# Row sums of the adjacency on GpSimd and wide reciprocals on VectorE in an eight-core graph network kernel

## The chip, the cores and the metric

The kernel runs on the 8 cores of one Trainium2 chip, as one program on all of them, each core with its own two batches of sixteen. Nothing is exchanged between cores. The metric is the device time of the slowest core in microseconds. Engines are named as the profile names them: PE (TensorE), DVE (VectorE), ACT (ScalarE), POOL (GpSimd) and SP (the queue that issues the DMAs). A core's instructions run in order on each engine and wait for other engines by semaphores written out by hand.

## The reference, cut to what matters

Four layers on x (1024 rows of 256) with one adjacency matrix adj (1024 x 1024, random weights, zero where there is no edge). The change lies in layer 0, attention with 8 heads, and in what layer 1 takes from adj:

```
scores = einsum('bhid,bhjd->bhij', q, k) / sqrt(HD) + adj * W_e[h]
scores = where(adj != 0, scores, -inf)
attn = softmax(scores, axis=-1)
x = layernorm(x + (attn @ v) @ W_o.T)              # layer 0
d_out = sum(adj, axis=1); d_in = sum(adj, axis=2)  # layer 1
s_out = rsqrt(d_out); s_in = rsqrt(d_in)
A_norm = s_out[:, :, None] * adj * s_in[:, None, :]
```

The row sums of the change are d_in. The wide reciprocals are those of the softmax row sums, spread over the 32 columns of a head, by which the attention output is scaled.

## The kernel before

Each batch runs through attention, then layers 1 to 3, which are long products with the turned adjacency. The attention stage goes over 64 units: unit u is head u % 8 of row tile u // 8, a tile being 128 rows. Four units make a group (G = 4, 32 columns of the output each), 16 groups a batch. All engines walk through turns n; what an engine does in a turn is written out by hand, with lags between the steps:

- PE, turn n: scores of unit n (L1497, two products of 512 columns into a pair of PSUM banks, of which there are two pairs), then a part of a group's attention product (L1549, two turns of four, 32 small products each), then the eight transposes of the probabilities of unit n - 2 (L1568) into three banks in rotation, four to a half unit. After the second part of a group's attention product it transposes the wide reciprocals (L1555).
- DVE, turn n: one instruction of its own kind adds the masked edge weights to the scores of unit n, writes them to SBUF and takes the row maximum (L1144, a 128 x 1024 pass and a short read of the accumulator). Then it copies the half units of unit n - 2 that are its own from PSUM to SBUF (L1184). Once in four turns (n = 4g + 5) it takes the reciprocals of four row sums (L1191) and then, for the group before, multiplies the output with them (L1206).
- ACT, turn n: exponential of unit n - 1 with its row sum (L828), then its half units of unit n - 2 (L852). A string of sixteen letters says who copies each half unit of eight units. In turns n % 4 == 3 it also copies 512 columns of the adjacency into a tile that nobody reads, only for the accumulator, which gives half a row sum of a tile (L865, two per tile). Once in four turns it widens the four reciprocals to 128 columns (L871), and once it copies their transpose out of PSUM (L880).
- POOL: for each tile t three passes of 128 x 1024 over the adjacency (no_edge L680, below L687, above L694) write the edge weights for heads of either sign into one of two buffers. no_edge of tile t waits until the max of the tile two before is through, since it takes over its buffer. For batch 0, tile 0 is prepared first of all; tile 0 of batch 1 during layer 3 of batch 0. After the last tile degree_root takes the inverse roots of the row sums (L649 to L661), and later the layer norms' roots come.
- SP: each batch loads the adjacency rows pair by pair, and when a pair of tiles is used up the turned adjacency over the same place (load_adjT, L532). It waits for the POOL passes and for the ACT row sums of the pair. Behind it in the same queue are the loads of x (L523) and the next batch's x_turned (L526).

At the start of batch 0 DVE writes the stacked q for the first pair of tiles itself, twelve casts of 32 x 512 (L1425) and two of 32 x 1024 (L1429), and PE's first scores wait for them.

The order of copies and its neighbours before the change:

```
MOVERS = "ADADADADADADADAA"
row_inv_wide = sb("row_inv_wide", [P, P])
dropped = sb("dropped", [P, HALF], BF16)
```

Of the kernel before, what the change touches and what calls it, by code (L numbers as in the profile page):

```python
# [26 lines left out]
BF16 = mybir.dt.bfloat16  # L27
I32 = mybir.dt.int32
ALU = mybir.AluOpType
ACT = mybir.ActivationFunctionType  # L30
# [3 lines left out]
P = 128  # L34
# [20 lines left out]
def gnn_stack_kernel(nc: bass.Bass, x, x_turned, adj, adj_turned, W_qT, W_kT, W_vT, W_e, W_oT, L1_gamma, L1_beta,  # L55
                     L1_W_self, L1_W_neigh, L2_W_rel, L2_b_rel, L2_W_root, L2_gamma, L2_beta, L3_eps, L3_W1, L3_b1, L3_W2, L3_b2, out):
    B, N, D = x.shape
    H = W_e.shape[0]
    HD = D // H
    HID = L3_W1.shape[1]  # L60
    NT = N // P
# [25 lines left out]
    AV_LAG = LAG + G + 1  # L87
    OUT_LAG = AV_LAG + len(AV_STEPS)
    TURNS = AV_LAG + UNITS - G + len(AV_STEPS)
    SCALE = float(HD) ** -0.5  # L90
    TERMS = 3

# [10 lines left out]
    with ctx:  # L103
# [42 lines left out]
        ident = sb("ident", [P, P])  # L146
# [2 lines left out]

        neg_max = sb("neg_max", [P, UNITS])  # L150
        row_sum = sb("row_sum", [P, UNITS])
        row_inv = row_sum
        row_inv_wide = sb("row_inv_wide", [P, P])
        r_bc = sb("r_bc", [P, P])

        bn6 = sb("bn6", [P, NT, 6])
# [8 lines left out]
        d_part = sb("d_part", [P, 2, NT, NH])  # L165
# [3 lines left out]
        s_deg = sb("s_deg", [P, 2, NT])  # L169
        ns_out = sb("ns_out", [P, NT])  # L170

        dropped = sb("dropped", [P, HALF], BF16)

        x0_at = place[0]

# [102 lines left out]
        rinv_ps = bank[7][:, P:2 * P]  # L278
# [8 lines left out]
        def tally(name, per_batch, base=0):  # L287
            return Tally(sem(name), per_batch, base)

        MOVERS = "ADADADADADADADAA"

        def v_late(b):

# [11 lines left out]
        CONSTS = 3  # L306

        KINDS = (2, 2, 1, 1)

        def pieces(b, l):  # L310

# [42 lines left out]
        v_dve = tally("v_dve", 2)  # L354

        sided = tally("sided", 3 * NT)
        din_done = tally("din_done", NT * NH)
        scores = tally("scores", UNITS)
        logits = tally("logits", UNITS)
        probs = tally("probs", UNITS)  # L360
# [4 lines left out]
        rinv_wide = tally("rinv_wide", GROUPS)  # L365
# [133 lines left out]
        def _(sp):  # L499
# [28 lines left out]
            def load_adjT(b, v, i):  # L528

                sp.wait_ge(sided.sem, sided.at(b, 3 * (2 * i + 2)))  # L530
                sp.wait_ge(din_done.sem, din_done.at(b, NH * (2 * i + 2)))
                sp.dma_start(rows(adjT_raw[v], i), adjT_t[b][:, 2 * i:2 * i + 2, :]).then_inc(adjT_in[i].sem, 16)  # L532

            def load_adj(b, v, i):
# [86 lines left out]
        def _(pool):  # L621
# [22 lines left out]
            def degree_root(b, kind):  # L644

                steps = deg_steps[kind]
                done = (din_done, adjT_hi_done)[kind]
                pool.wait_ge(done.sem, done.at(b, NT * NH))
# [12 lines left out]
                nc.gpsimd.tensor_tensor(s_deg[:, kind, :], degp[:, kind, :], deg0[:, kind, :], ALU.subtract)\  # L661
                    .then_inc(steps.sem, 1)
# [27 lines left out]
            def above(b, v, t):  # L690
# [3 lines left out]
                nc.gpsimd.tensor_tensor(sided_tile(b, t)[:, N:2 * N], adj_n[v][:, t, :], sided_tile(b, t)[:, N:2 * N],  # L694
                                        ALU.add).then_inc(sided.sem, 1)

            def batch(b, v, has_next):
                for t in range(1, NT):
                    for step in (no_edge, below, above):
                        step(b, v, t)  # L700
                    if b == 0 and t == 2:
                        pool.wait_ge(weights_in, 16 * WEIGHT_DMAS)
                        nc.gpsimd.tensor_tensor(w_ns[:, :, 1, :], w_ns[:, :, 1, :], w_ns[:, :, 0, :], ALU.add)\
                            .then_inc(consts, 1)
                degree_root(b, 0)
                for half in range(NH):
                    for kind in (1, 0):
# [65 lines left out]
        def _(act):  # L773
# [34 lines left out]
            def batch(b, v, has_next):  # L808
# [9 lines left out]
                for n in range(TURNS + 1):  # L818
# [24 lines left out]
                    if LAG <= n < UNITS + LAG:  # L843
# [4 lines left out]
                        for k in (2 * u, 2 * u + 1):  # L848
                            if moved_by("A", k):
# [2 lines left out]
                                nc.scalar.activation(pT[:, u % PT_SLOTS, k % 2 * TPH:(k % 2 + 1) * TPH, :],  # L852
                                                     pT_bank(k).rearrange("p (j i) -> p j i", j=TPH), ACT.Copy)\
                                    .then_inc(pT_act.sem, 1)
                    if n % TPH == 3 and n < UNITS:
                        t, half = n // H, n % H // TPH

                        if b == 0 and t == 0 and half == 0:
                            act.wait_ge(adj_first_in, 16)
                        elif (t % 2 == 0 or b == 0 and t == 1) and half == 0:  # L860
                            act.wait_ge(adj_in[t // 2].sem, adj_in[t // 2].at(b, 16))
                        if t >= 1 or half == 1:

                            act.wait_ge(din_done.sem, din_done.at(b, NH * t + half))
                        nc.scalar.activation(dropped, adj_n[v][:, t, half * HALF:(half + 1) * HALF], ACT.Copy,  # L865
                                             accum_out=d_part[:, 0, t, half:half + 1]).then_inc(din_done.sem, 1)
                    if n >= G + 2 and (n - G - 2) % G == 0 and (n - G - 2) // G < GROUPS:
                        g = (n - G - 2) // G

                        act.wait_ge(rinv_done.sem, rinv_done.at(b, g + 1))  # L870
                        nc.scalar.activation(row_inv_wide.rearrange("p (r d) -> p r d", r=G),  # L871
                                             row_inv[:, G * g:G * g + G].unsqueeze(2).to_broadcast([P, G, HD]), ACT.Copy)\
                            .then_inc(rinv_wide.sem, 1)
                    if 0 <= n - UNITS - LAG < EARLY_ADJT:
                        adjT_high(n - UNITS - LAG)
                    if n >= OUT_LAG and (n - OUT_LAG) % G == 0 and (n - OUT_LAG) // G < GROUPS:
# [157 lines left out]
        def _(dve):  # L1034
# [78 lines left out]
            def batch(b, v, has_next):  # L1113
# [41 lines left out]
                for n in range(TURNS + 1):  # L1155
# [31 lines left out]
                    if n >= G + 1 and (n - G - 1) % G == 0 and (n - G - 1) // G < GROUPS:  # L1187
                        g = (n - G - 1) // G

                        dve.wait_ge(probs.sem, probs.at(b, G * g + G))  # L1190
                        nc.vector.reciprocal(row_inv[:, G * g:G * g + G], row_sum[:, G * g:G * g + G])\  # L1191
                            .then_inc(rinv_done.sem, 1)
                    if n == UNITS + LAG:
                        dve.wait_ge(x_in.sem, x_in.at(b, 16))
# [243 lines left out]
        def _(pe):  # L1438
# [31 lines left out]
            def batch(b, v, has_next):  # L1470
# [53 lines left out]
                for n in range(LAG, TURNS):  # L1524
# [26 lines left out]
                                                 start=j == 0, stop=j == NT - 1)  # L1551
                    if 0 <= g < GROUPS and step == len(AV_STEPS) - 1:

                        pe.wait_ge(rinv_wide.sem, rinv_wide.at(b, g + 1))
                        nc.tensor.transpose(rinv_ps, row_inv_wide, ident).then_inc(av.sem, 1)  # L1555
                    if LAG <= n < UNITS + LAG:
                        u = n - LAG

# [230 lines left out]
```

## Time and profile before

| | |
|---|---|
| median of 3 runs | 578.45 us (578.36 to 597.09) |
| span of the profiled execution, core 5 | 578.0 us |
| spans of the eight cores | 571.0 to 578.0 us |
| PE busy | 556.1 us, 96% |
| DVE busy | 428.0 us, 74% |
| ACT busy | 382.1 us, 66% |
| POOL busy | 227.2 us, 39% |
| chain that ended last | PE 87%, ACT 5%, DVE 4% |
| attention stages in the profile | about 32 to 168 us and 307 to 444 us |

Busy times are unions of the spans in which an engine executes; matmuls are pipelined and their ends modelled. A timeline row gives start and duration of one instruction. The next one on the same engine often starts before the first has ended, so what an instruction takes from its engine is the step from start to start. The chain of waits follows the work that ended last backwards, at each step to what released it.

### The profile page before, as it was taken

To read this page: it belongs to the slowest core of one execution; us is meant where nothing else is said; L and a number is where in the kernel's file an instruction comes from. 1 tells how busy PE (TensorE), PEld (TensorE's weight loads), DVE (VectorE), ACT (ScalarE), POOL (GpSimd) and SP (SyncE) were. 2 spreads that over 40 slices of the span, in tenths; PEclk is the share of its full clock that TensorE was granted. 3 is DMA by queue.
4 is the path that set the end of the run, shared out by engine and by line. 5 is a ranking of instruction groups with operands and counts; after the bars stand their busy time and mean duration, and the time that the engine had idled before them with its cause. 6 is when DMAs were issued, how large, how long until landed. Compare 5 with 4: busy or idle time off the path is not lost.

```text
span 578.0 us, 13202 instructions; the slowest of 8 cores (571.0 to 578.0 us)
## 1 busy us (share of the span) xinstructions
PE 556.1 (96%) x5116; PEld 464.9 (80%) x5116; DVE 428.0 (74%) x899; ACT 382.1 (66%) x800; POOL 227.2 (39%) x185
## 2 busy tenths in 40 slices
PE   6969999999999999999999999999999999999995
PEld 5847888888874999988898778888887489899885
DVE  4679999999959676563377999999996867546175
ACT  3569999999967544040356999999996764201152
POOL 0546545554045245000372944545504624501042
PEclk8989999999999999999999999999999999999999
DMA  6678211301240000000577312130222000000002
GB/s 194 147 197 264 59 72 39 95 7 70 75 146 2 1 2 1 1 1 0 117 188 247 116 45 87 28 103 2 75 74 75 0 1 2 1 1 1 1 1 74
DMA packets 20306, 37.73 MB, mean 65 GB/s; under 512 B 4432, under 2 KB 11344, under 8 KB 20240
## 3 DMA queue, kind: packets, MB, share of 16 engines
q1 hardware_dynamic: 20240, 36.85, 22.2%
q8 instruction: 41, 0.67, 0.5%
q14 instruction: 25, 0.20, 0.1%
HBM read 24.39 MB, written 2.10 MB: 46 GB/s over the span
## 4 chain that ended last, share of the span: by engine, by line
PE 87%; ACT 5%; DVE 4%; issue 2%; DMA 1%; POOL 0%; DVEq 0%; SPq 0%; POOLq 0%; ACTq 0%
PE psum L1568 19%; PE psum L1441 12%; PE psum L1442 12%; PE psum L1443 12%; PE psum L1497 10%; PE psum L1549 10%; PE psum L1605 2%; PE psum L1630 2%; PE psum L1646 2%; PE psum L1465 2%; ACT row L828 2%; PE psum L1511 2%; PE psum L1555 1%; ACT xn L887 1%; DMA xT<-in_x_turned_dram 1%
## 5 line engine op out<-in xcount | busy, mean ns | idle before, releaser
L1144 DVE CUSTOM_DVE_ANT_0 row<-psum,adj_sided,we_neg 128x1024 f32<-128x1024 f32 x120 | 153.1, 1276 | 2.8 <-PE psum L1497 1.7
L828 ACT ACTIVATE row<-row,neg_max 128x1024 f32<-128x1024 f32 x128 | 147.0, 1148 | 5.6 <-DVE neg_max L1144 4.5
L1568 PE MATMUL psum<-ident,row 128*128 128x128 f32 x1024 | 136.2, 276 | 2.3 <-ACT pT L852 1.0
L1568 PEld LDWEIGHTS psum<-ident,row 128*128 128x128 f32 x1024 | 114.3, 141 | 22.0 <-ACT row L828 7.5
L1497 PE MATMUL psum<-ks,qs 96*128 96x512 f32 x256 | 91.3, 438 | 4.3 <-issue 3.2
L680 POOL TENSOR_SCALAR adj_sided<-adj_n 128x1024 f32<-128x1024 f32 x15 | 54.6, 3642 | 99.4 <-DVE neg_max L1144 75.3
L852 ACT ACTIVATE pT<-psum 128x512 f32<-128x512 f32 x144 | 83.0, 589 | 1.2 <-PE psum L1568 0.9
L1184 DVE COPY pT<-psum 128x512 f32<-128x512 f32 x112 | 77.0, 687 | 8.2 <-PE psum L1568 7.2
L1441 PE MATMUL psum<-z_lo,adjT_hi 128*128 128x256 f32 x256 | 74.4, 291 | 0.0
L633 POOL TENSOR_TENSOR rstd<-var_e,nhalf 128x4 f32<-128x4 f32 (+2 forms) x26 | 27.1, 1046 | 120.1 <-DVE minus_mean L1110 73.2
L1443 PE MATMUL psum<-z_hi,adjT_lo 128*128 128x256 f32 x256 | 72.4, 283 | 0.0
L1442 PE MATMUL psum<-z_hi,adjT_hi 128*128 128x256 f32 x256 | 72.4, 283 | 0.0
L1549 PEld LDWEIGHTS psum<-pT,v_sb 128*32 128x32 f32 x2048 | 52.2, 109 | 22.1 <-issue 22.1
L1549 PE MATMUL psum<-pT,v_sb 128*32 128x128 f32 x2048 | 68.8, 276 | 0.0
L1441 PEld LDWEIGHTS psum<-z_lo,adjT_hi 128*128 128x128 f32 x256 | 49.1, 192 | 0.8 <-issue 0.5
L1442 PEld LDWEIGHTS psum<-z_hi,adjT_hi 128*128 128x128 f32 x256 | 49.1, 192 | 0.6 <-issue 0.5
L1443 PEld LDWEIGHTS psum<-z_hi,adjT_lo 128*128 128x128 f32 x256 | 49.1, 192 | 0.0
L1497 PEld LDWEIGHTS psum<-ks,qs 96*128 96x128 f32 x256 | 39.2, 191 | 5.5 <-issue 4.7
L687 POOL TENSOR_TENSOR adj_sided<-adj_n,adj_sided 128x1024 f32<-128x1024 f32 x15 | 35.8, 2387 | 1.3
L694 POOL TENSOR_TENSOR adj_sided<-adj_n,adj_sided 128x1024 f32<-128x1024 f32 x15 | 35.8, 2389 | 1.2
L757 POOL TENSOR_TENSOR cur<-cur,b_bc 128x256 f32<-128x256 f32 x16 | 13.9, 906 | 45.5 <-PE psum L1443 45.5
L1605 PE MATMUL psum<-w_ns,nT 128*128 128x512 f32 x64 | 28.7, 596 | 0.9 <-ACT nT L900 0.9
(173 smaller groups left out, 992.7 us busy)
## 6 DMA issues: line engine op xcount, KB each, us to landing
adjT_raw<-in_adj_turned_dram SPq DMA_DIRECT2D x8, 1024.0 KB, 5.2
adj_n<-in_adj_dram SPq DMA_DIRECT2D x7, 1024.0 KB, 7.7
ks<-k_hi SPq DMA_DIRECT2D x27, 128.0 KB, 2.6
qs<-q_hi SPq DMA_DIRECT2D x52, 64.0 KB, 2.4
x<-in_x_dram SPq DMA_DIRECT2D x2, 1024.0 KB, 5.3
ks<-k_lo SPq DMA_DIRECT2D x13, 128.0 KB, 2.7
qs<-q_lo SPq DMA_DIRECT2D x26, 64.0 KB, 2.4
out_dram<-y_out SPq DMA_DIRECT2D x3, 512.0 KB, 5.9
```

The source lines that it names most:

```text
L680: nc.gpsimd.tensor_scalar(sided_tile(b, t)[:, N:2 * N], adj_n[v][:, t, :], 0.0, -MASKED, ALU.is_equal, ALU.mult).then_inc(sided.sem, 1)
L828: nc.scalar.activation(row[:, u % ROW_SLOTS, :], row[:, u % ROW_SLOTS, :], ACT.Exp, scale=-1.0, bias=neg_max[:, u:u + 1], accum_out=row_su ...
L852: nc.scalar.activation(pT[:, u % PT_SLOTS, k % 2 * TPH:(k % 2 + 1) * TPH, :], pT_bank(k).rearrange("p (j i) -> p j i", j=TPH), ACT.Copy)\
L1144: nc.vector.tensor_tensor_reduce(row[:, n % ROW_SLOTS, :], score_pair(n), tile, we_neg[:, h:h + 1], 3e38, ALU.add, ALU.min, neg_max[:, n:n ...
L1184: nc.vector.tensor_copy(pT[:, u % PT_SLOTS, k % 2 * TPH:(k % 2 + 1) * TPH, :], pT_bank(k).rearrange("p (j i) -> p j i", j=TPH))\
L1441: nc.tensor.matmul(dst, lhs_hi, rhs_lo, start=start, stop=False)
L1442: nc.tensor.matmul(dst, lhs_hi, rhs_hi, start=False, stop=False)
L1443: return nc.tensor.matmul(dst, lhs_lo, rhs_hi, start=False, stop=stop)
L1497: last = nc.tensor.matmul(score_bank(n, half), qs[v][0:TERMS * HD, pair % 2, slot(h), t % 2 * P:(t % 2 + 1) * P], ks[0:TERMS * HD, half, s ...
L1549: nc.tensor.matmul(out_ps[HD * r:HD * (r + 1), :], v_sb[:, j, h * HD:(h + 1) * HD], pT[:, u % PT_SLOTS, j, :], start=j == 0, stop=j == NT - 1)
L1568: last = nc.tensor.transpose(pT_bank(k)[:, i * P:(i + 1) * P], row[:, u % ROW_SLOTS, j * P:(j + 1) * P], ident)
L1605: last = nc.tensor.matmul(bank[ZS_BANK[t]], nT[:, c, t * P:(t + 1) * P], w_ns[:, c, :, :].rearrange("p a d -> p (a d)"), start=c == 0, sto ...
```

## The change

Three edits, with what goes with them:

1. The row sums of the adjacency leave ACT. After the three passes of a tile POOL adds the right half of the tile's 1024 columns to the left half, in place, then again, six times, down to 16 partial sums a row (row_folds). Each addition waits for the one before. After the last tile three more (end_folds) take all tiles from 16 partial sums to 2, where degree_root goes on as before. SP's load of the turned adjacency waits for these additions in place of ACT's copies. The unread tile is gone.
2. The wide reciprocals are written by DVE in one instruction, from four row sums read 32 times each, in place of DVE's four reciprocals and ACT's widening. The tile has two buffers; from group 2 on DVE waits until PE is through with the group two before. PE waits for DVE's semaphore.
3. One more half unit of sixteen is copied by ACT and not by DVE: the second half of the fourth unit of eight.

```diff
-        MOVERS = "ADADADADADADADAA"
+        MOVERS = "ADADADAAADADADAA"
...
-                sp.wait_ge(din_done.sem, din_done.at(b, NH * (2 * i + 2)))
+                sp.wait_ge(din_steps.sem, din_steps.at(b, FOLDS * (2 * i + 2)))
...
+            def row_folds(b, v, t):
+
+                width = N
+                for i in range(FOLDS):
+                    width //= 2
+                    if i == 0:
+                        pool.wait_ge(sided.sem, sided.at(b, 3 * t + 3))
+                    else:
+                        pool.wait_ge(din_steps.sem, din_steps.at(b, FOLDS * t + i))
+                    dst = row_parts[:, t, :] if i == FOLDS - 1 else adj_n[v][:, t, 0:width]
+                    nc.gpsimd.tensor_tensor(dst, adj_n[v][:, t, 0:width], adj_n[v][:, t, width:2 * width], ALU.add)\
+                        .then_inc(din_steps.sem, 1)
+
+            def end_folds(b):
...
             def batch(b, v, has_next):
+                row_folds(b, v, 0)
                 for t in range(1, NT):
-                    for step in (no_edge, below, above):
+                    for step in (no_edge, below, above, row_folds):
                         step(b, v, t)
...
+                end_folds(b)
                 degree_root(b, 0)
...
-                    if n % TPH == 3 and n < UNITS:
...
-                        nc.scalar.activation(dropped, adj_n[v][:, t, half * HALF:(half + 1) * HALF], ACT.Copy,
-                                             accum_out=d_part[:, 0, t, half:half + 1]).then_inc(din_done.sem, 1)
-                    if n >= G + 2 and (n - G - 2) % G == 0 and (n - G - 2) // G < GROUPS:
-                        g = (n - G - 2) // G
-
-                        act.wait_ge(rinv_done.sem, rinv_done.at(b, g + 1))
-                        nc.scalar.activation(row_inv_wide.rearrange("p (r d) -> p r d", r=G),
-                                             row_inv[:, G * g:G * g + G].unsqueeze(2).to_broadcast([P, G, HD]), ACT.Copy)\
-                            .then_inc(rinv_wide.sem, 1)
...
                         dve.wait_ge(probs.sem, probs.at(b, G * g + G))
-                        nc.vector.reciprocal(row_inv[:, G * g:G * g + G], row_sum[:, G * g:G * g + G])\
+                        if g >= 2:
+
+                            dve.wait_ge(av.sem, av.at(b, g - 1))
+                        nc.vector.reciprocal(row_inv_wide[:, g % 2, :].rearrange("p (r d) -> p r d", r=G),
+                                             row_sum[:, G * g:G * g + G].unsqueeze(2).to_broadcast([P, G, HD]))\
                             .then_inc(rinv_done.sem, 1)
...
-                        pe.wait_ge(rinv_wide.sem, rinv_wide.at(b, g + 1))
-                        nc.tensor.transpose(rinv_ps, row_inv_wide, ident).then_inc(av.sem, 1)
+                        pe.wait_ge(rinv_done.sem, rinv_done.at(b, g + 1))
+                        nc.tensor.transpose(rinv_ps, row_inv_wide[:, g % 2, :], ident).then_inc(av.sem, 1)
```

## Rows read from the trace of the kernel before

**Rows 1.** Windows: us, busy us of PE, PEld, DVE, ACT, POOL; clock, DMA.
```profile
96.00:144.00 48.00, 48.00 (x657) 38.85 (x659) 45.41 (x86) 47.71 (x104) 25.21 (x9) 1.00 0.20 60
```

**Rows 2.** The chain in attention, starts of group products: start us, us, what.
```profile
104.31 1.01 PE psum L1549 x32
...
112.16 1.01 PE psum L1549 x32
...
119.95 1.01 PE psum L1549 x32
...
333.23 1.01 PE psum L1549 x32
...
427.50 1.01 PE psum L1549 x32
```

**Rows 3.** Timeline of ACT: start us, us, engine, line, operation, tiles, shapes, idle before.
```profile
102.19 0.61 ACT L852 ACTIVATE pT<-psum 128x512 f32<-128x512 f32 x1
102.67 0.33 ACT L871 ACTIVATE row_inv_wide<-row_sum 128x128 f32<-128x128 f32 x1
102.91 1.16 ACT L828 ACTIVATE row<-row,neg_max 128x1024 f32<-128x1024 f32 x1
...
104.53 0.62 ACT L865 ACTIVATE dropped<-adj_n 128x512 bf16<-128x512 f32 x1
```

**Rows 4.** Timeline of PE at the last transposes of batch 0.
```profile
160.96 1.14 PE L1568 MATMUL psum<-ident,row 128*128 128x128 f32 x8 [0.23 <-ACT row L828]
```

**Rows 5.** Timeline of DVE in the attention stage.
```profile
107.16 1.27 DVE L1144 CUSTOM_DVE_ANT_0 row<-psum,adj_sided,we_neg 128x1024 f32<-128x1024 f32 x1
108.36 0.08 DVE L1144 DVE_READ_ACCUMULATOR2_ANT neg_max<- 128x1 f32 x1
...
108.97 0.17 DVE L1191 RECIPROCAL row_sum<-row_sum 128x4 f32<-128x4 f32 x1
109.05 0.26 DVE L1206 TENSOR_TENSOR oT<-psum,r_bc 128x128 f32<-128x128 f32 x1
109.23 1.27 DVE L1144 CUSTOM_DVE_ANT_0 row<-psum,adj_sided,we_neg 128x1024 f32<-128x1024 f32 x1
```

**Rows 6.** Single lines: ns min/median/max, first and last start us, forms.
```profile
L1191 DVE RECIPROCAL row_sum<-row_sum x32: 166/170/175, 46.4 to 437.7; 128x4 f32<-128x4 f32 x32
L1055 DVE RECIPROCAL we_step<-we_step x1: 196/196/196, 4.9 to 4.9; 128x8 f32<-128x8 f32 x1
L1044 DVE TENSOR_SCALAR we_step<-we_step x1: 172/172/172, 3.9 to 3.9; 128x8 f32<-128x8 f32 x1
L703 POOL TENSOR_TENSOR w_ns<-w_ns x1: 1277/1277/1277, 58.3 to 58.3; 128x512 f32<-128x512 f32 x1
L757 POOL TENSOR_TENSOR cur<-cur,b_bc x16: 732/738/1195, 283.8 to 554.8; 128x256 f32<-128x256 f32 x16
```

**Rows 7.** Timeline of POOL in batch 1, tiles 2 and 3.
```profile
325.60 3.63 POOL L680 TENSOR_SCALAR adj_sided<-adj_n 128x1024 f32<-128x1024 f32 x1 [0.83 <-DVE neg_max L1144]
...
331.78 2.38 POOL L694 TENSOR_TENSOR adj_sided<-adj_n,adj_sided 128x1024 f32<-128x1024 f32 x1
341.46 3.64 POOL L680 TENSOR_SCALAR adj_sided<-adj_n 128x1024 f32<-128x1024 f32 x1 [7.30 <-DVE neg_max L1144]
```

**Rows 8.** Timeline of SP, the last load of the turned adjacency in batch 0.
```profile
159.85 0.37 SPq L532 DMA_DIRECT2D adjT_raw<-in_adj_turned_dram  x1
```

**Rows 9.** Timelines at the start: first two core 4, the others core 5.
```profile
19.78 2.36 POOL L694 TENSOR_TENSOR adj_sided_first<-adj_n,adj_sided_first 128x1024 f32<-128x1024 f32 x1
21.27 1.60 DVE L1425 CAST qs<-q_hi 32x512 fp32r<-32x512 f32 x2
22.85 0.19 POOL L768 TENSOR_SCALAR one_eps<-one_eps 128x1 f32<-128x1 f32 x1
25.52 0.86 DVE L1425 CAST qs<-q_hi 32x512 fp32r<-32x512 f32 x2
32.51 0.83 PE L1497 MATMUL psum<-ks,qs 96*128 96x512 f32 x2 [3.23 <-issue]
```

More of the change, by code:

```diff
@@ L89, in gnn_stack_kernel @@
     TURNS = AV_LAG + UNITS - G + len(AV_STEPS)
+    PARTS = 16
     SCALE = float(HD) ** -0.5
@@ L151, in gnn_stack_kernel @@
         row_sum = sb("row_sum", [P, UNITS])
-        row_inv = row_sum
-        row_inv_wide = sb("row_inv_wide", [P, P])
+        row_inv_wide = sb("row_inv_wide", [P, 2, P])
         r_bc = sb("r_bc", [P, P])
@@ L170, in gnn_stack_kernel @@
         ns_out = sb("ns_out", [P, NT])
-        dropped = sb("dropped", [P, HALF], BF16)
+        row_parts = sb("row_parts", [P, NT, PARTS])
         x0_at = place[0]
@@ L308, in gnn_stack_kernel @@
         KINDS = (2, 2, 1, 1)
+        FOLDS = (N // PARTS).bit_length() - 1
+        END_FOLDS = PARTS.bit_length() - 2
         def pieces(b, l):
@@ L356, in gnn_stack_kernel @@
         sided = tally("sided", 3 * NT)
-        din_done = tally("din_done", NT * NH)
+        din_steps = tally("din_steps", NT * FOLDS)
+        din_ends = tally("din_ends", END_FOLDS)
         scores = tally("scores", UNITS)
@@ L364, in gnn_stack_kernel @@
         rinv_done = tally("rinv_done", GROUPS)
-        rinv_wide = tally("rinv_wide", GROUPS)
         av = tally("av", GROUPS)
@@ L646, in degree_root @@
                 steps = deg_steps[kind]
-                done = (din_done, adjT_hi_done)[kind]
-                pool.wait_ge(done.sem, done.at(b, NT * NH))
+                if kind == 0:
+                    pool.wait_ge(din_ends.sem, din_ends.at(b, END_FOLDS))
+                else:
+                    pool.wait_ge(adjT_hi_done.sem, adjT_hi_done.at(b, NT * NH))
                 nc.gpsimd.tensor_tensor(deg[:, kind, :], d_part[:, kind, :, 0], d_part[:, kind, :, 1], ALU.add)\
@@ L695, in above @@
                                         ALU.add).then_inc(sided.sem, 1)
+            def row_folds(b, v, t):
[4 more added lines that the diff above has]
+                        pool.wait_ge(sided.sem, sided.at(b, 3 * t + 3))
+                    else:
+                        pool.wait_ge(din_steps.sem, din_steps.at(b, FOLDS * t + i))
[3 more added lines that the diff above has]
+            def end_folds(b):
+                width = PARTS
+                for i in range(END_FOLDS):
+                    width //= 2
+                    if i == 0:
+                        pool.wait_ge(din_steps.sem, din_steps.at(b, FOLDS * NT))
+                    else:
+                        pool.wait_ge(din_ends.sem, din_ends.at(b, i))
+                    dst = d_part[:, 0, :, :] if i == END_FOLDS - 1 else row_parts[:, :, 0:width]
+                    nc.gpsimd.tensor_tensor(dst, row_parts[:, :, 0:width], row_parts[:, :, width:2 * width], ALU.add)\
+                        .then_inc(din_ends.sem, 1)
             def batch(b, v, has_next):
+                row_folds(b, v, 0)
                 for t in range(1, NT):
-                    for step in (no_edge, below, above):
+                    for step in (no_edge, below, above, row_folds):
                         step(b, v, t)
@@ L854, in batch @@
                                     .then_inc(pT_act.sem, 1)
-                    if n % TPH == 3 and n < UNITS:
[L856 to L864, printed above, removed]
-                        nc.scalar.activation(dropped, adj_n[v][:, t, half * HALF:(half + 1) * HALF], ACT.Copy,
-                                             accum_out=d_part[:, 0, t, half:half + 1]).then_inc(din_done.sem, 1)
-                    if n >= G + 2 and (n - G - 2) % G == 0 and (n - G - 2) // G < GROUPS:
-                        g = (n - G - 2) // G
-                        act.wait_ge(rinv_done.sem, rinv_done.at(b, g + 1))
-                        nc.scalar.activation(row_inv_wide.rearrange("p (r d) -> p r d", r=G),
-                                             row_inv[:, G * g:G * g + G].unsqueeze(2).to_broadcast([P, G, HD]), ACT.Copy)\
-                            .then_inc(rinv_wide.sem, 1)
                     if 0 <= n - UNITS - LAG < EARLY_ADJT:
```

## The prediction, made before the result was known

> **What bounds the kernel now.** I read the page first, then the core list (all eight cores run the same program, 571.0 to 578.0 us; the profile is of the slowest), then the attention stage by windows, chain and timelines, because every line of the change lies there. The attention stage runs once per batch, twice in all, with 64 units (8 row tiles of 8 heads) each. In it two engines have no room left: in 48 us of batch 0 the PE is busy 48.00 us and ACT 47.71, DVE 45.41, POOL 25.21 [rows 1]. The reader is to see that full PE and full ACT are different claims, and that the chain decides between them. The chain is nearly all PE: in a group of four units it goes from one attention product to the same place four units on in 7.79 us where nothing disturbs it, and in 7.85 where ACT is late once [rows 2]. Batch 1, from 333.23 to 427.50, is 12 groups in 94.27 us, 7.86 each [rows 2]; the 7.85 and 7.79 of batch 0 average 7.82, so I take 7.84 for both. So ACT's fullness costs only the difference to 7.79, between 0.03 us a group (alternately 0.06 and nothing) and 0.07. That is the first thing the change can win, and its ceiling: PE's own work isn't touched.
>
> **ACT.** A timeline gives the step from start to start, which is what an instruction takes from its engine's time. On ACT a half-unit copy takes 102.67 - 102.19 = 0.48 us, the wide reciprocals 102.91 - 102.67 = 0.24, a row-sum copy 0.62 [rows 3]. In eight units the change removes 2 x 0.62 + 2 x 0.24 = 1.72 and adds one copy, 0.48: ACT does 1.24 us less in 15.7. Its late pieces go, and PE should run at its own 7.79. Worth about 0.05 x 31 groups = 1.5 us at most (two batches of some 15.5 groups between head and tail).
> At the last units of a batch the chain runs through ACT, a row-sum copy among it, and PE waits 0.23 us for the last exponential [rows 4]. PE itself is free 0.23 us earlier, so each batch gains 0.2 there and not the 0.62: 0.4 in all. At the start of batch 1 I allow 0.2 by the same reading.
>
> **DVE.** Per group of four units, steps of one timeline [rows 5]: the max with its read of the accumulator 1.20 (108.36 - 107.16), a half-unit copy 0.61, the reciprocal of four values 0.08, the o product 0.18. Before, eight units hold 8 x 1.20 + 7 x 0.61 + 2 x 0.08 + 2 x 0.18 = 14.4 us of 15.7. After, a group holds 4 x 1.20 + 3 x 0.61 + 0.18 + R = 6.81 + R, where R is the wide reciprocal of 128 values, which no row shows. DVE becomes the bound where R exceeds 7.79 - 6.81 = 0.98 us.
> What bounds R: if reciprocals went at the rate of a copy (0.61 us for 512 values), R would be about 0.2. But a reciprocal of 4 values lasts 170 ns and one of 8 lasts 196 [rows 6]; an ordinary instruction on 8 values lasts 172 [rows 6]. The 26 ns for 4 more values make 6.5 ns each: R = 0.08 + 124 x 0.0065 = 0.89 us. From above: the o product (128 values, step 0.18) and the copy (512 values, 0.61) lie on a line of 1.1 ns a value with a fixed part of 0.04 us [rows 5]; if the reciprocal's step of 0.08 had no more fixed than that, its 4 values took 0.04, 10.7 ns each, and R = 1.4. I take 0.89, the straight line through the two reciprocals there are: DVE then needs 7.70 of 7.79 us, 99%, as full as ACT was before, and that cost PE a few hundredths a group. I charge 0.01 to 0.02 for it, so 7.80 to 7.81: a gain of about 1.2 us over 31 groups instead of 1.5. The place of the long instruction is kind: it comes at the turn whose unit is now copied wholly by ACT, and the next two PE turns hold 2 x 1.0 us of attention product, so the next exponential isn't awaited yet. The o product behind it used to wait for ACT's copy of the reciprocals; that wait now lies under R. The new wait of DVE on the product two groups back has long been met. The PE's wait for the wide reciprocals moves from ACT to DVE, and they are there three PE turns before their transpose.
>
> **POOL and the row sums.** Each tile gets six dependent additions, of 512, 256, 128, 64, 32 and 16 values. 512 values last 1.277 us, 256 last 0.738 [rows 6]; their line (2.1 ns a value, 0.2 fixed) gives 0.47, 0.33, 0.27 and 0.23 for the others. With six gaps of 0.08 that is 3.8 us, and three more additions at the end 1.1. Cover: POOL is idle 7.30 us between tiles in the steady state [rows 7], so 3.8 is hidden; without that cover every us beyond 7.30 would be a us per tile, 14 times. The tight place is tile 2 of batch 1, with 0.83 us of idle time before it [rows 7]: it starts 3.0 us later and its three steps end at 331.78 + 2.38 + 3.0 = 337.2, while the max that needs it starts at about 341.4, when the next tile is released [rows 7]. Hidden. The degrees are ready some 15 us before the end of attention rather than after it; nobody waited for them.
> SP's loads of the turned adjacency now wait for POOL's additions instead of ACT's copies. The last one of batch 0 left at 159.85 [rows 8], when ACT's last row-sum copy was done; it will leave behind the x load, about 15 us earlier. It is 1 MB next to little other traffic and its reader comes after attention: nothing either way. Nothing else in SP's queue is held longer.
>
> **The one place where POOL costs something.** The additions of tile 0 of batch 0 start where the kernel waits for DVE's casts of q: on the profiled core POOL is through with its first work at 22.85 + 0.19 = 23.04, the casts begin at 25.52, and the first scores at 32.51 come directly behind their end [rows 9]. A pair of casts lasts 0.86 us there. On core 4, where POOL still ran an addition (19.78 + 2.36 = 22.14) when they began at 21.27, the pair lasted 1.60 us [rows 9]: these casts wait for a running POOL instruction. The six additions would run from 23.1 to 26.9, so about 1.4 us of them, cut into four pieces, fall among the casts. Lower bound 0.2 (only the piece that runs at 25.52), upper about 1.1 here and some 2 on cores where the casts start earlier after POOL. I take 0.8, added once, on the path.
> The Trainium skill, Advanced Engine Details and Errata, section VectorE Performance Modes, says that the second SBUF port of VectorE is shared with GpSimd, so that two-port instructions and GpSimd's block each other; the 1.60 against 0.86 agrees. The reciprocals of four, some of which ran under POOL additions, last 175 ns at most [rows 6], so I charge R nothing for this.
>
> **Sum.** Against the profiled span of 578.0: steady state -1.2, tails -0.4, head of batch 1 -0.2, casts +0.8: -1.0, so 577.0. The median of the runs, 578.45, lies 0.45 over that span, so 577.4.
>
> **Rivals.**
> 1. The wide reciprocal makes DVE the bound (the other side: slower). For it: instructions on few values hardly depend on their number, so the 170 ns of the 4-value reciprocal may be mostly floor and the true slope above 6.5 ns. Against it: it needs R over 0.98, 7.3 ns a value, and the only slope there is lies below. At 8.3 ns a value (4-value step 0.08 plus 124 x 0.0083) R = 1.11, a group takes 7.92 instead of 7.84, 31 x 0.08 = 2.5 us lost, with tails still a little better (-0.3), casts +0.8 and half a us for the wait chains of a full DVE: +3.5, so 582. It decides from R = 0.98 on; slower than before at all from about 1.01. The two reciprocals of the trace lie between, nearer to it than to one value a cycle.
> 2. The reciprocal is cheap (R under 0.6) and the casts lose next to nothing: -1.5 - 0.6 + 0.2, so 576.5. For it only that small instructions are poor witnesses; against it the 26 ns.
> 3. POOL comes late: its additions of few values cost twice the line, or are held up by DVE. It would need 7.3 us a tile instead of 3.8; then 14 tiles x the excess. At 8 us, +10: 588. Against it: POOL's durations hardly vary in the attention stage.
> 4. The casts lose 2 us or more on the slowest core while the rest goes as forecast: 579.
>
> **Chances.** Forecast 0.47 (576.8 to 578.2), rival 1 0.33 (580 to 583.5), rival 2 0.08, rival 3 0.03, rival 4 0.09. The range 575.8 to 583 leaves out the end of rival 1, rival 3 and the low end of rival 2. Only rival 3, or R at its upper bound of 1.4 (31 x 0.37, +11.5), comes near 2%, which is about what a measurement of this kernel can tell from no change: faster 0.01, same 0.96, slower 0.03.
>
> **What would show it.** R: the duration of the 128-value reciprocal; around 0.95 us is the forecast, 1.1 or more is rival 1, 0.3 rival 2. The chain's group: 7.80 against 7.92. In the windows of the attention stage ACT should fall to some 90% busy and DVE rise to about 99%, and PE waits for ACT's exponentials should go. POOL's six additions: 3.8 us, idle time left before a tile some 3.5. The casts: durations over 0.42 us while POOL adds, and the first scores 0.8 us later against the same core's start. The forecast is wrong if PE gets gaps that end with DVE's max or with DVE's half-unit copies.

## The result, and the profile after

The changed kernel is slightly slower: 580.45 us median of 20 runs against 578.33 of 20 runs before, a ratio of 1.0043 with a 95% interval from 1.0032 to 1.0054, so some 2.5 us more. (Some executions of either kernel fall into a second, slower state; ratios, intervals and profiles here are of the others, the medians are of all.) The forecast was 577.4, 1 us less than before; the range of 575.8 to 583.0 holds the value, but the sign was the other one. The profiled execution has spans of 574.0 to 577.8 us on the eight cores, the longest on core 2.

The windows of core 2 in the stretch of [rows 1] (us, busy us of PE, PEld, DVE, ACT, POOL, clock, DMA) and the chain at the first attention product of three groups of four units:

```profile
96.00:144.00 48.00, 47.89 (x636) 39.00 (x634) 47.17 (x81) 45.45 (x87) 37.38 (x34) 1.00 0.21 61
```

```profile
102.20 1.08 PE psum L1567 x32
...
110.10 1.08 PE psum L1567 x32
...
117.97 1.08 PE psum L1567 x32
```

DVE went from 45.41 to 47.17, ACT from 47.71 to 45.45, POOL from 25.21 to 37.38, much as the change says. But a group takes 7.90 and 7.87 us, where [rows 2] has 7.79 and 7.85. Over both batches nearly every group of the changed kernel takes 7.87, and before they alternate between 7.79 and 7.86: PE lost the better half of its groups instead of winning the worse half. Why, the DVE timeline shows, of core 2 ahead of the product at 110.10 (the last two rows are of ACT and PE in the same stretch):

```profile
107.02 0.69 DVE L1198 COPY pT<-psum 128x512 f32<-128x512 f32 x1 [0.17 <-PE psum L1586]
107.65 1.28 DVE L1158 CUSTOM_DVE_ANT_0 row<-psum,adj_sided,we_neg 128x1024 f32<-128x1024 f32 x1
108.86 0.08 DVE L1158 DVE_READ_ACCUMULATOR2_ANT neg_max<- 128x1 f32 x1
108.86 0.95 DVE L1208 RECIPROCAL row_inv_wide<-row_sum 128x128 f32<-128x128 f32 x1
109.73 0.23 DVE L1224 TENSOR_TENSOR oT<-psum,r_bc 128x128 f32<-128x128 f32 x1
...
109.16 0.29 ACT L894 ACTIVATE r_bc<-psum 128x128 f32<-128x128 f32 x1
...
109.35 0.71 PE L1515 MATMUL psum<-ks,qs 96*128 96x512 f32 x2
```

The o product ends at 109.96, and PE's next attention product starts at 110.10, 0.14 later: it writes the bank that the o product reads, and waits for it (o_norm). ACT's r_bc, for which the o product waits as well, was done at 109.16 + 0.29 = 109.45. In the kernel before, the copy ahead of the reciprocal and the o product of [rows 5], and PE's rows behind them, are (core 5, PE's scores and product last):

```profile
108.36 0.69 DVE L1184 COPY pT<-psum 128x512 f32<-128x512 f32 x1
...
108.94 0.71 PE L1497 MATMUL psum<-ks,qs 96*128 96x512 f32 x2
109.59 1.08 PE L1549 MATMUL psum<-pT,v_sb 128*32 128x128 f32 x32
```

From the end of the max to the o product it was 109.05 - 108.36 = 0.69 us, a copy and a short reciprocal, and now it is 109.73 - 108.86 = 0.87, the wide reciprocal. Then 0.28 us passed between the o product's end and PE's product, now 0.14. In that group PE was late through ACT; where it isn't (run 4 below), 0.22 us pass. If the signal takes the 0.14, the slack was 0.08 to 0.14, and of the 0.18 us more on the chain 0.04 to 0.10 are lost, once in every group: 7.87 is 0.08 above 7.79. PE's own rows agree: from the start of the last scores to the attention product it takes 110.10 - 109.35 = 0.75 us here and 0.72 in most groups of batch 0, against 109.59 - 108.94 = 0.65 before and 110.29 - 109.65 = 0.64 in run 4.

The wide reciprocal itself is what was forecast (DVE, the line's view: ns minimum, median, maximum), and so are POOL's additions and its idle time between tiles (timeline, idle time before in brackets):

```profile
L1208 DVE RECIPROCAL row_inv_wide<-row_sum x32: 941/947/949, 46.0 to 439.5; 128x128 f32<-128x128 f32 x32
```

```profile
105.90 3.36 POOL L712 TENSOR_TENSOR adj_n<-adj_n 128x512 f32<-128x512 f32 x5
109.35 0.22 POOL L712 TENSOR_TENSOR row_parts<-adj_n 128x16 f32<-128x16 f32 x1
113.11 3.63 POOL L685 TENSOR_SCALAR adj_sided<-adj_n 128x1024 f32<-128x1024 f32 x1 [3.55 <-DVE neg_max L1158]
```

The second loss is at the start. Core 1 has both the additions among the casts and PE's wait behind them:

```profile
23.53 3.58 POOL L712 TENSOR_TENSOR adj_n<-adj_n 128x512 f32<-128x512 f32 x5
23.99 1.95 DVE L1443 CAST qs<-q_hi 32x512 fp32r<-32x512 f32 x2
25.97 0.57 DVE L1443 CAST qs<-q_lo 32x512 fp32r<-32x512 f32 x1
...
32.23 1.19 PE L1515 MATMUL psum<-ks,qs 96*128 96x512 f32 x2 [4.49 <-issue]
```

The first pair takes 1.95 us, against 0.86 in [rows 9]; PE idles 4.49 us (3.23 in [rows 9]), and its first scores take 1.19 (0.83 there).

To lay the time out I take four stretches from each core's timeline and their medians over the eight cores: the 14 casts; from the first scores to the first attention product ("head"); from the first to the last attention product of batch 0 and of batch 1.

| kernel, us | casts | head | attention 0 | attention 1 |
|---|---|---|---|---|
| before | 6.77 | 14.47 | 120.17 | 120.58 |
| changed | 8.23 | 15.33 | 120.61 | 120.78 |

That is 1.5 for the casts, 0.9 for the head, 0.4 and 0.2 for attention. Attention's figures hide a gain: the last step of each stretch, with the wait of [rows 4] in it, fell from 6.98 to 6.70 and from 6.97 to 6.67 us, so the 14 groups ahead of it lost 0.7 and 0.5. What lies between the two attention stages and behind the second differs by 0.1 and 0.2. (That sum, 3.3, is over the 2.3 by which the median spans differ, since the casts also began half a us sooner on the median core.)

### The profile page after: what moved, and what is told of

It is laid out like the page before. It is cut to its first block, busy times and chain, and to the rows that moved or that the text cites. A ratio compares the mean times of both kernels' runs of the same rounds, so it can differ in the third digit from the quotient of the medians.

```text
span 577.8 us, 13201 instructions; the slowest of 8 cores (574.0 to 577.8 us)
## 1 busy us (share of the span) xinstructions
PE 557.1 (96%) x5116; PEld 468.2 (81%) x5116; DVE 439.7 (76%) x883; ACT 371.1 (64%) x720; POOL 282.1 (49%) x287
## 4 chain that ended last, share of the span: by engine, by line
PE 83%; DVE 4%; SPq 4%; ACT 3%; issue 2%; DMA 2%; POOL 0%; DVEq 0%; POOLq 0%; ACTq 0%
PE psum L1586 19%; PE psum L1567 11%; PE psum L1515 10%; PE psum L1460 10%; PE psum L1459 10%; PE psum L1461 10%; SPq L487 3%; PE psum L1623 2%; PE psum L1648 2%; PE psum L1664 2%; PE psum L1483 2%; PE psum L1529 2%; PE psum L1573 1%; ACT xn L901 1%; PE psum L1467 1%
## 5 line engine op out<-in xcount | busy, mean ns | idle before, releaser
L1586 PEld LDWEIGHTS psum<-ident,row 128*128 128x128 f32 x1024 | 116.2, 141 | 18.6 <-issue 6.2
L885 ACT ACTIVATE pT<-psum 128x512 f32<-128x512 f32 x160 | 91.3, 593 | 7.8 <-PE psum L1586 7.8
L1198 DVE COPY pT<-psum 128x512 f32<-128x512 f32 x96 | 66.0, 687 | 6.9 <-PE psum L1586 6.2
L712 POOL TENSOR_TENSOR adj_n<-adj_n 128x512 f32<-128x512 f32 (+4 forms) x80 | 49.0, 612 | 6.1
```

The lines of the kernel that those rows point to most:

```text
L712: nc.gpsimd.tensor_tensor(dst, adj_n[v][:, t, 0:width], adj_n[v][:, t, width:2 * width], ALU.add)\
L1198: nc.vector.tensor_copy(pT[:, u % PT_SLOTS, k % 2 * TPH:(k % 2 + 1) * TPH, :], pT_bank(k).rearrange("p (j i) -> p j i", j=TPH))\
L1586: last = nc.tensor.transpose(pT_bank(k)[:, i * P:(i + 1) * P], row[:, u % ROW_SLOTS, j * P:(j + 1) * P], ident)
```

## The experiments

**1. First sums later.** The changed kernel with the first tile's additions of batch 0 behind the three passes of tile 1, when the casts are over.

```diff
-                row_folds(b, v, 0)
+                if b > 0:
+                    row_folds(b, v, 0)
                 for t in range(1, NT):
...
+                    if b == 0 and t == 1:
+                        row_folds(b, v, 0)
+                    row_folds(b, v, t)
```

> The changed kernel, but POOL's six additions of tile 0 of batch 0 stand behind the three passes of tile 1, so none runs while DVE casts q at the start. Theory A (the casts wait for POOL, and the longer gap of PE ahead of the first scores lets its clock fall): the fourteen casts take 6.8 us again on cores where they began after POOL's first work, in place of 8.0 to 9.0, the stretch from first scores to first attention product falls from 15.3 to some 14.5, and the ratio to the kernel before goes from 1.0043 to about 1.000 (-2.3 us). Rival B (the casts are slow for another reason, or another stage takes up the time): the casts stay at 8 to 9 us and the ratio stays at 1.004.

Ratio 1.0019 [1.0008, 1.003]; the casts take 6.77 us again, on seven cores within 0.02, and attention stays at 120.60 and 120.78. So POOL's additions among the casts cost 1.4 us of the 2.5 (0.0024 of 578). The rest lies elsewhere. The head fell only to 14.92, with four cores still at 15.4 or more, so its 0.9 us isn't a matter of the casts alone.

**2 and 3. The o product ahead of the reciprocal,** on DVE, and on ACT the copy of the turned reciprocals (r_bc) ahead of the two half units; run 3 has the edit of run 1 too.

```diff
+ the block with oT (and its wait for r_bc_done) ahead of the block with reciprocal
+ the block with r_bc (ACT) ahead of the turn's half units
```

> The changed kernel with two instructions moved: DVE does the o product of the group before ahead of the wide reciprocal, and ACT copies the reciprocals' transpose ahead of its two half units in that turn. DVE and ACT do the same work. Theory C (PE's first attention product of a group waits for the o product, which stands behind the 0.86 us reciprocal): the four-unit group goes from 7.87 to 7.79 us, 31 x 0.08 = 2.3 us less, ratio about 1.000. Rival D (DVE is simply full at 98% busy, whatever the order): the group stays at 7.87 and the ratio at 1.004.

> Both moves at once. If A and C hold and add up: 1.0043 - 0.0040 - 0.0040 = 0.996, so some 2.1 us faster than the kernel before, which would make it the best version. If only one holds: 1.000. If neither: 1.004.

1.0044 [1.0025, 1.0063] and 1.0013 [1.0003, 1.0023]: nothing won. The group still takes 7.87, and PE's timeline shows that the lost time only moved:

```profile
116.44 1.12 PE L1586 MATMUL psum<-ident,row 128*128 128x128 f32 x8
117.31 0.71 PE L1515 MATMUL psum<-ks,qs 96*128 96x512 f32 x2
117.95 1.08 PE L1567 MATMUL psum<-pT,v_sb 128*32 128x128 f32 x32
```

The attention product now follows its scores after 0.64 us, as it does where nothing disturbs it, but the transposes ahead of them take 0.87 instead of 0.79. ACT's r_bc now stands in front of the half units whose banks these transposes want: its two copies start 0.20 us ahead of them (116.24 and 116.44), in the changed kernel 0.36 (108.20 and 108.56). That this is the wait is read from the order and these rows; no run tests it, and the moves on DVE and on ACT were not run one by one. At this point a full DVE (98% busy), which loses a little wherever the order puts it, looked the better theory.

**4. Row sums on POOL alone.** The kernel before with the first edit only: ACT widens, and DVE copies as many half units as before.

> The kernel before with the row sums moved to POOL and nothing else: ACT widens the reciprocals, DVE copies seven of sixteen half units. Theory A with C: ACT gets 1.24 us of air in eight units, the group goes to 7.79 as the o product isn't behind anything, so attention gains 1.2 to 1.5 us, and the start loses its 2.3 us as in the changed kernel: ratio 1.0015. If the loss of the changed kernel came from the reciprocals alone, this one would be faster than before: 0.997. If POOL's additions slowed DVE in the attention stage too: 1.004 or more.

0.999 [0.9978, 1.0001]. Attention takes 119.36 and 119.49 us, a group 7.79 (one in batch 1 7.93), although the casts cost 8.38:

```profile
97.29 1.01 PE psum L1572 x32
...
105.07 1.01 PE psum L1572 x32
...
112.86 1.01 PE psum L1572 x32
```

So ACT's relief is worth 0.8 + 1.1 = 1.9 us, of which 1.2 in the 28 groups and 0.7 in the last steps, and nothing on POOL takes it back in attention. Set on top of this kernel, the second and third edits together cost 1.25 us in batch 0 and 1.3 in batch 1: they give it all back and more. The timeline of the same core has the slack of the o product where nothing is late:

```profile
109.81 0.26 DVE L1229 TENSOR_TENSOR oT<-psum,r_bc 128x128 f32<-128x128 f32 x1
...
109.65 0.71 PE L1520 MATMUL psum<-ks,qs 96*128 96x512 f32 x2
110.29 0.42 PE L1572 MATMUL psum<-pT,v_sb 128*32 128x128 f32 x8
```

**5. Wide reciprocals and the half unit alone.** The kernel before with edits two and three, the row sums on ACT. One thing differs from the second edit: the wide tile has one buffer, so DVE also waits for PE's transpose of the group before.

> The kernel before with the second and third edit alone: DVE writes the wide reciprocals (one buffer, so from group 1 on it also waits for the transpose of the group before), one more half unit of sixteen copied by ACT; the row sums stay on ACT. Theory D (a nearly full DVE inside the loop costs each group about 0.08 us, whatever POOL does): DVE's demand is that of the changed kernel, so groups of 7.86 to 7.90 us, attention 0.4 us or more longer than before in each batch (before 120.2 and 120.6, changed kernel 120.6 and 120.8); ACT is as full as before too, so it may come out worse than the changed kernel's attention. The casts at the start keep 6.77 us. Ratio to before 1.001 to 1.004. Rival E (POOL's additions slow DVE's work in attention through what the two share): here there are none, so groups of 7.80 and a ratio of 0.998 or less.

1.0037 [1.0024, 1.0051]. The casts keep 6.78. Attention takes 121.9 us in both batches, 1.3 to 1.8 over before: groups of 7.87 to 7.94, now with ACT about as full as before (47.38 of 48 us) on top of the long reciprocal. The wait for the one buffer costs nothing where it was read: the reciprocal starts at 107.07, as the max ends. The loss is there without one addition on POOL; how much of it ACT causes and how much the reciprocal's place, this run doesn't part.

**6 and 7. Less work for DVE, in two places.** Run 1 with one more half unit of sixteen given to ACT: in the sixth unit of eight (run 6), or in the seventh (run 7), whose copy by DVE stands just ahead of the max and the wide reciprocal.

```diff
-        MOVERS = "ADADADAAADADADAA"
+        MOVERS = "ADADADAAADAAADAA"
...
+        MOVERS = "ADADADAAADADAAAA"
```

> The changed kernel with the first sums of batch 0 moved behind tile 1's passes (as in the run before) and a second half unit of sixteen taken from DVE by ACT (the second half of the sixth unit of eight). In eight units DVE does 0.61 us less, ACT 0.48 more: of 48 us of attention DVE should be busy 45.4 (from 47.2), ACT 46.9 (from 45.5). Theory D: the room on DVE is what was missing, so the group falls from 7.87 to 7.79 to 7.82 and attention to 119.4 to 119.9 in both batches, a ratio of 0.996 to 0.998. Rival C (the o product's place behind the long reciprocal is the cause): it stands where it stood, so the group stays at 7.87 and the ratio at 1.002.

> The changed kernel, first sums later, and one more half unit of sixteen taken from DVE by ACT, as in the run that relieved DVE, but another one: the second half of the seventh unit of eight, which is DVE's copy just ahead of the max and the wide reciprocal of every second group. Theory G (a chain sets the group: transposes on PE, DVE's copy of them, max, wide reciprocal, o product, next attention product; only what lies in that chain counts, not how full DVE is): every second group loses 0.61 us of its chain, so groups of 7.79 and 7.87 in turn or 7.79 throughout, attention 119.4 to 120.1 us in each batch against 120.6 and 121.2. Theory D (DVE's fullness): it has the same demand as the run that relieved DVE, so the same 121.2. Ratio by G 0.997 to 0.999, by D 1.003.

("The run before" in the first text is run 1.) Run 6: 1.0034 [1.002, 1.0049]. DVE is down to 45.31 of 48 us, as free as in the kernel before, and the group is 7.87 all the same (windows, and the chain's first products):

```profile
96.00:144.00 48.00, 47.92 (x646) 38.98 (x636) 45.31 (x80) 46.16 (x89) 36.54 (x34) 1.00 0.21 62
```

```profile
103.08 1.08 PE psum L1571 x32
...
110.95 1.08 PE psum L1571 x32
...
118.81 1.08 PE psum L1571 x32
```

So it isn't how full DVE is; that theory falls. Attention as a whole even takes 121.22 and 121.31 us, 0.6 and 0.5 more than in run 1: a few groups take up to 8.2, and the last steps 6.98 again; what makes them late stays open. Run 7 was to shorten the chain of every second group. Its ratio is 1.0096 [1.0078, 1.0114]: the untouched groups take 7.87, and those meant to win 8.20. DVE's timeline of one of these says why:

```profile
116.70 0.95 DVE L1212 RECIPROCAL row_inv_wide<-row_sum 128x128 f32<-128x128 f32 x1
117.94 0.29 DVE L1228 TENSOR_TENSOR oT<-psum,r_bc 128x128 f32<-128x128 f32 x1 [0.29 <-ACT r_bc L898]
```

The half units that ACT took over stand in its queue ahead of r_bc, and the o product waits for that. The chain to the o product has a branch over ACT, and I had priced only the one over DVE.

**8. The reciprocal one turn later.** Run 1 with the wide reciprocal at n = 4g + 6, behind the max that follows the o product, and the half units dealt out so that ACT copies both halves in that turn; each engine has as many as in the changed kernel.

```diff
-        MOVERS = "ADADADAAADADADAA"
+        MOVERS = "AAADADADAAADADAD"
...
-                    if n >= G + 1 and (n - G - 1) % G == 0 and (n - G - 1) // G < GROUPS:
-                        g = (n - G - 1) // G
+                    if n >= G + 2 and (n - G - 2) % G == 0 and (n - G - 2) // G < GROUPS:
+                        g = (n - G - 2) // G
```

> The changed kernel, first sums later, with DVE's wide reciprocals one turn later (behind the max that follows the o product of the group before, ahead of nothing that PE needs at once; their transpose on PE is two turns behind still) and the half units dealt out anew, as many for each engine, so that the turn of the reciprocal again has none for DVE. Demand on DVE is unchanged (47.2 of 48 us). Theory G: the reciprocal leaves the chain to the attention product, the group falls to 7.79 to 7.81, attention to 119.4 to 119.7 in each batch, ratio 0.9965. Theory D: DVE is as full as before, the group stays at 7.85 to 7.90, ratio 1.002.

0.997 [0.9959, 0.9981]. Windows, and two first products of the chain:

```profile
96.00:144.00 48.00, 48.00 (x664) 39.38 (x664) 47.44 (x84) 45.77 (x86) 38.36 (x35) 1.00 0.19 60
```

```profile
101.42 1.01 PE psum L1571 x32
...
109.22 1.01 PE psum L1571 x32
```

DVE is fuller than in the changed kernel, 47.44 of 48, and PE has its 7.80 and less; attention takes 119.46 and 119.70 us. The DVE timeline of the next group has what is now between the max and the o product:

```profile
115.78 0.08 DVE L1162 DVE_READ_ACCUMULATOR2_ANT neg_max<- 128x1 f32 x1
115.78 0.69 DVE L1202 COPY pT<-psum 128x512 f32<-128x512 f32 x1
116.38 0.28 DVE L1228 TENSOR_TENSOR oT<-psum,r_bc 128x128 f32<-128x128 f32 x1
116.58 1.28 DVE L1162 CUSTOM_DVE_ANT_0 row<-psum,adj_sided,we_neg 128x1024 f32<-128x1024 f32 x1
```

0.60 us instead of 0.87. The edit moves two things, the reciprocal out of this place and a copy into it, and no run parts them; but r_bc wasn't what the o product waited for in the changed kernel (ready at 109.45, used at 109.73). With run 4 (0.69 us there, 7.79 a group) and run 6 (a DVE with room, 7.87) this shows the cause of the loss in attention: not DVE's load, nor the reciprocal's length by itself, but that so long an instruction stands between the max and the o product. Runs 2 and 3 mark the limit: with the o product ahead of the reciprocal, and r_bc ahead of the half units, the same 0.08 us a group is lost in another place.

**9. Row sums on POOL alone, first ones later** (edits of runs 4 and 1).

> The kernel before with the first edit alone (row sums on POOL), and the first tile's sums of batch 0 moved behind tile 1's passes. Attention took 119.4 and 119.5 us with the first edit alone, and the move takes the casts at the start from 8.4 back to 6.8 us: about 1.5 us less than the run with the first edit alone (0.999), so 0.9965, if both effects add; 0.999 if the start is set by something else.

0.9966 [0.9952, 0.998], as expected: the effects add. Casts 6.77, attention 119.36 and 119.49. It beats before by 2 us, as run 8 does.

**10 and 11. A filled start.** 24 transposes of the identity into a bank nobody reads, on PE between v's last product and the first scores, added to run 9 (twice, for its interval) and to run 8.

```diff
             pe.wait_ge(qk_lo.sem, qk_lo.at(0, 8))
+            for _ in range(24):
+                nc.tensor.transpose(bank[7][:, 0:P], ident, ident)
             for b in range(B):
```

> The run before (row sums on POOL alone, first ones later) with 24 more transposes of the identity into a bank that nobody reads, on PE between the last product of v and the first scores, where PE otherwise idles 3.2 us while DVE casts q. Theory F (the idle time makes the granted clock fall, and the first scores and transposes run at half the clock): the clock stays at its full level there, the first scores take 0.8 us or less on all cores and the time from first scores to first attention product falls from 14.5 to 15.4 us to under 14; ratio 0.001 to 0.003 lower than the run before. Against it: ACT and DVE, not PE, set that head, or the clock falls for another reason: no difference, or 0.5 us slower if the fillers end late.

> The kernel with row sums on POOL alone, first ones later, and the filled start, again, for its interval: the earlier executions gave 573.6 and 574.7 us against 577.7 to 579.2 before, so a ratio of 0.991 to 0.994.

> The run before with the 24 transposes of the identity on PE while DVE casts q (as in the run with a filled start). If both effects add: first scores to first attention product 12.8 us, casts 6.8, attention as in the run before; some 1.5 to 2 us less than that run. With theory G this is the changed kernel made the best one: ratio 0.992 to 0.994. With D: 0.998 to 1.000.

The first set of run 10 gave no interval; the second gave 0.9938 [0.9924, 0.9951], and run 11 gave 0.9929 [0.9916, 0.9942], 573.89 us against 577.94. They are the two fastest kernels of this study (the run before, in the last text above, is run 8). The head falls from 15.37 us (run 9) and 14.48 (run 8) to 12.80. Core 2 by windows, in run 9 and in the second profile of run 10 (the number behind POOL's is PE's granted clock):

```profile
32.00:36.00 4.00, 4.00 (x11) 3.15 (x10) 1.90 (x3) 1.66 (x3) 0.00 (x0) 0.50 0.94 294
36.00:40.00 4.00, 3.50 (x18) 2.57 (x17) 2.93 (x5) 1.60 (x3) 3.68 (x2) 0.78 1.02 327
```

```profile
32.00:36.00 4.00, 3.22 (x20) 2.26 (x18) 3.72 (x8) 2.98 (x5) 3.51 (x1) 1.00 0.97 229
36.00:40.00 4.00, 2.97 (x23) 2.49 (x22) 3.90 (x8) 3.54 (x8) 3.84 (x3) 1.00 0.86 240
```

Without it PE idled 3.23 us and then ran at 0.50 of its clock, the lower of its two levels (1.2 GHz); with it the idle time is 0.50 us, and the level 2.4 GHz throughout. Not every core keeps it: on core 6 of the second profile the clock falls later (0.57 from 40 to 44 us), and its head takes 14.05. The clock, which nothing ahead of the prediction spoke of, holds up to 2.6 us of this kernel's head.

## Why the prediction was wrong, point by point

- **R, the wide reciprocal: right.** Forecast 0.89 us of DVE's time and a duration around 0.95; measured a step of 109.73 - 108.86 = 0.87 and 947 ns. With the 0.08 of [rows 5] for four values that is (0.87 - 0.08) / 124 = 6.4 ns a value.
- **"The place of the long instruction is kind": this step failed.** It asked only who waits for the exponential behind the reciprocal. The working did name the o product behind it, and said that its old wait "now lies under R", but not who waits for the o product: PE's next attention product. The rows for it were in the trace of before: 0.28 us between the o product's end and that product, of which 0.14 is the signal's own way by the changed kernel's rows. Against that stood R in place of a copy and a short reciprocal, 0.87 for 0.69. Forecast 7.80 to 7.81 a group, measured 7.87 (28 full groups, where the sum had 31). The term "steady state -1.2" came out at +1.2, the largest miss of the sum (the head missed by 0.9, the casts by 0.7), and run 8, which takes the reciprocal from that place and nothing else from DVE, gives 2.2 us back (120.60 + 120.78 against 119.46 + 119.70).
- **"99%, as full as ACT was before, and that cost PE a few hundredths a group": not so.** Run 8 has DVE at 98.8% and PE at 7.79 to 7.80; run 6 has it at 94% and PE at 7.87. What I took for the price of fullness is the price of a place. The same holds for reading ACT's 99% in [rows 1], though there the relief was real: run 4 gives 1.2 us in the groups, where I had counted 1.5 at most, and 0.7 in the last steps, where I had 0.4.
- **POOL's additions: right.** 3.7 us a tile (forecast 3.8), 3.3 to 3.6 idle before the next in batch 0's steady state (forecast 3.5), hidden in attention as run 4 shows.
- **The casts: the mechanism right, the size not.** Forecast 0.8; the stretch grew by 1.5 (median core), and run 1 gave back 1.4. My "about 1.4 us of them" counted the overlap on the profiled core, where the casts started 2.5 us after POOL was free; on core 1 of the changed kernel they start 0.4 after. On core 1 a pair stood for 1.95 us while five additions ran 3.58 us, hardly longer than the 3.36 they take in attention: DVE pays, POOL doesn't. The port shared by VectorE and GpSimd, of which the Trainium skill speaks (Advanced Engine Details and Errata, section VectorE Performance Modes), fits these rows.
- **The first scores after the casts: not in the forecast.** The head took 0.9 us more on the median core, and the first scores take 1.19 us on all eight cores, before on two. How much of it the change causes stays open: cores of one kernel fall at about 12.8, 14.0 to 14.5, or 15.4, the kernel before has seven below 14.6 and one at 15.37, run 1 has four at 15.4 or more with the casts as before. That the level comes from PE's idle time, and that it costs this much, is shown by runs 10 and 11.
- **Tails (-0.4): right, the head of batch 1 (-0.2): not.** The wait of [rows 4] has shrunk: from the first of the last 16 transposes to the next product it takes 1.97 us, before 2.24, and the last step of each stretch lost 0.3. But the head of batch 1 is the same (15.89 and 15.87), and the stretch up to batch 1 and the one behind it came out 0.1 and 0.2 us longer. The 0.2 us behind batch 1 stand in every run with the sums on POOL, 132.96 to 132.99, and not in run 5, 132.73; their cause stays open.
- **SP's loads: right.** The last load of the turned adjacency left at 144.92, directly behind x, and no stretch became shorter by it.

## What to carry to other kernels

When an instruction is lengthened or moved on a queue, write down for each instruction behind it who waits for its result, and subtract that slack, taken from the trace, from the added time; how busy the engine is says neither that it will cost nor that it won't. A relief for an engine is worth what the chain through it gives back, so an exchange between engines that puts a longer piece into the only chain with 0.1 us of slack can eat a relief of 2 us. In front of a stage that starts at once after a wait of PE, look at the granted clock of its first microseconds, and try to fill the wait.

## What the runs showed of the hardware that was not expected

- PE's clock: after 3.2 us of idle time on PE the head ran in part at 1.2 GHz on most cores (on core 2 of run 9 the granted clock is 0.50 for a whole 4 us window), and 24 transposes of 2.78 us in all, put into that idle time, kept it at 2.4 GHz there. In the three profiles with the filling 20 of 24 cores have a head of 12.8 us and four one of 14.05. In the eight without it and with the casts undisturbed 6 of 64 cores have 12.8, 29 have 14.0 to 14.5 and 29 have 15.4 to 15.6.
- A wide reciprocal goes at 6.4 ns a value, some six times the 1.1 ns of the o product and the copy in [rows 5], and it took 941 to 949 ns in all 32 places, many of them under POOL's work: it isn't held up as the casts are.
- A cast of 32x512 that runs while POOL adds can take more than twice its 0.42 us, while POOL's additions hardly lengthen.
